# Cross-attention of a two-layer decoder: another order of the transfers in the one DMA queue

### Which function is being tuned?

```python
qh = (x @ Wq + bq).reshape(B, Tq, H, HD)        # H = 16 heads of HD = 8
kh = (ctx @ Wk + bk).reshape(B, Tk, H, HD)
vh = (ctx @ Wv + bv).reshape(B, Tk, H, HD)
logits = einsum('bqhd,bkhd->bhqk', qh, kh) / sqrt(HD)     # layer 0: causal mask
out = einsum('bhqk,bkhd->bqhd', softmax(logits), vh).reshape(B, Tq, D)
x = layernorm(x + out @ Wo + bo)
```

### Which lines change?

In the cross-attention the program of the DMA queue for one group is put in another order. Before: residual, collecting of sums and values, the reciprocals' round trip, store, q pieces, k pieces, load. After: load, residual, collecting, q pieces, round trip, k pieces, store. The load of group n + 2 stands at the head of the same step, and waits for the context transposes of group n, the last readers of the buffer, instead of those of group n + 1. No other engine's program is changed.

```diff
             def group(i, u):
                 n = 2 * i + u
+                if not (isinstance(n, int) and n >= GROUPS - 2):
+                    sp.wait_ge(cT_ps, 2 * n + 2)
+                    sp.sem_inc(passed, 1)
+                    load(n + 2, u)
                 if positive(n):
                     load_residual(n - 1)
                     place_o(n - 1, *prev_group(i, u))
+                if not is_last(n):
+                    place_q(n + 1, *next_group(i, u))
                 if positive(n):
                     spread_recs(n - 1)
+                if not is_last(n):
+                    place_k(n + 1, *next_group(i, u))
                 if positive(n - 1):
                     store(n - 2)
-                if not is_last(n):
-                    place_q(n + 1, *next_group(i, u))
-                    place_k(n + 1, *next_group(i, u))
-                if not (isinstance(n, int) and n >= GROUPS - 2):
-                    sp.wait_ge(cT_ps, 2 * n + 4)
-                    sp.sem_inc(passed, 1)
-                    load(n + 2, u)
```

### Where does the old version spend its time?

The page is one execution under the profiler, slowest core; times in us unless marked ns, Lnnn a source line. Parts: engine busy times, 40 slices in busy tenths (PEclk is TensorE's granted clock), DMA queues, the critical chain, the costliest instruction groups (busy, mean ns, idle before and its releaser), DMA issues. The chain is left out here.

```text
span 2055.3 us, 41358 instructions
## 1 busy us (share of the span) xinstructions
PE 1484.5 (72%) x15285; PEld 983.2 (48%) x15285; DVE 1297.9 (63%) x3068; ACT 810.0 (39%) x1170; POOL 717.0 (35%) x635
## 2 busy tenths in 40 slices
PE   3897288676847364689888888888456666662998
PEld 2665144343427242366666665655334334342665
DVE  5887256565647532578778778787335556563675
ACT  1332155443411111456556555555144444440331
POOL 4678102222333110234454454454300232222465
PEclk9999589888775555899999999999678778885998
DMA  1122444556425303223122122120236655642222
GB/s 41 57 80 64 88 75 108 104 105 116 109 67 159 108 3 80 37 44 42 32 52 42 32 53 42 22 43 1 68 50 118 107 97 106 98 95 80 72 88 66
DMA packets 204946, 146.70 MB, mean 71 GB/s; under 512 B 18724, under 2 KB 177667, under 8 KB 204772
## 3 DMA queue, kind: packets, MB, share of 16 engines
q1 hardware_dynamic: 204260, 143.43, 33.4%
q0 software_dynamic: 512, 0.85, 0.2%
HBM read 70.51 MB, written 26.74 MB: 47 GB/s over the span
## 5 line engine op out<-in xcount | busy, mean ns | idle before, releaser
L1926 POOL TENSOR_TENSOR l_attn_p_lo<-l_attn_prob,l_attn_p_hi 64x1024 f16<-64x1024 f32 x64 | 182.5, 2852 | 388.2 <-ACT l_attn_p_hi L2024 388.2
L537 DVE TRANSPOSE_TENSOR_REDUCE l_xattn_mt<-l_xattn_score 128x32 f32<-128x1024 f32 x128 | 158.7, 1240 | 212.3 <-PE l_xattn_score L685 211.3
L492 ACT ACTIVATE l_xattn_prob<-l_xattn_score 128x1024 f32<-128x1024 f32 x128 | 130.9, 1023 | 242.8 <-PE l_xattn_score L700 242.8
L428 POOL TENSOR_SCALAR l_xattn_var_eps<-l_xattn_mv 128x8 f32<-128x8 f32 x16 | 4.0, 251 | 477.8 <-DVE l_xattn_mv L582 477.8
L685 PE MATMUL l_xattn_score<-q_st,k_st 128*64 128x256 f16 x1024 | 95.2, 316 | 81.2 <-DMA k_st<-l_xattn_k_lo 62.5
L2209 PE MATMUL l_attn_bank<-l_attn_wv,l_attn_xT 128*128 128x512 f32 x256 | 132.4, 599 | 1.7 <-issue 1.2
L2280 PE MATMUL l_attn_extra<-l_attn_wo,l_attn_oT 128*128 128x128 f32 x1024 | 131.1, 282 | 3.2 <-ACT l_attn_oT L2005 2.1
L2015 ACT ACTIVATE l_attn_prob<-l_attn_score 128x1024 f32<-128x1024 f32 x64 | 65.6, 1024 | 171.3 <-PE l_attn_score L2242 171.3
L2280 PEld LDWEIGHTS l_attn_extra<-l_attn_wo,l_attn_oT 128*128 128x128 f32 x1024 | 122.0, 194 | 19.2 <-issue 16.0
L2258 PE MATMUL l_attn_score<-l_attn_v_hi,l_attn_p_hi 128*128 128x65 f16 x896 | 90.6, 196 | 55.9 <-issue 46.4
L2024 ACT ACTIVATE l_attn_p_hi<-l_attn_score 64x1024 f16<-64x1024 f32 x128 | 130.2, 1018 | 1.5
(11 more groups left out here) (355 smaller groups left out, 3853.0 us busy)
## 6 DMA issues: line engine op xcount, KB each, us to landing
l_xattn_x<-after_l_attn SPq DMA_DIRECT2D x16, 512.0 KB
l_xattn_c<-in_ctx_dram SPq DMA_DIRECT2D x16, 512.0 KB, 11.1
q_st<-l_xattn_q_hi SPq DMA_DIRECT2D x128, 64.0 KB
k_st<-l_xattn_k_hi SPq DMA_DIRECT2D x32, 256.0 KB, 7.6
l_xattn_x_res<-after_l_attn SPq DMA_DIRECT2D x16, 512.0 KB, 11.6
l_xattn_num<-l_xattn_av SPq DMA_DIRECT2D x32, 256.0 KB
l_xattn_rec<-l_xattn_recs SPq DMA_DIRECT2D x64, 128.0 KB
after_l_xattn<-l_xattn_y SPq DMA_DIRECT2D x16, 512.0 KB, 4.5
```

Source lines behind the costliest of these rows:

```text
L492: nc.scalar.activation(prob[:, t2, :], score[t2][:, :, :].rearrange("p a c -> p (a c)"), ACT.Exp)\
L537: nc.vector.tensor_reduce(mt[:, :], score[t2][:, :, :].rearrange("p a (c q) -> p (a c) q", q=32), AX.X, ALU.max, apply_transpose=True).the ...
L1926: nc.gpsimd.tensor_tensor(p_lo[64:128, t2, :, 1, :], prob[64:128, t2, :, :], p_hi[64:128, t2, :, 1, :], ALU.subtract).then_inc(p_lo1_ok, 1)
```

### How long did it take before?

| | before |
|---|---|
| device time, median of 3 runs | 2059.55 us (2057.19 to 2065.66) |
| span of the profiled execution | 2055.3 us |
| TensorE matmul busy | 1484.5 us, 72% |
| VectorE busy | 1297.9 us, 63% |
| ScalarE busy | 810.0 us, 39% |
| GpSimd busy | 717.0 us, 35% |
| cross-attention of layer 0, from first to last scores | 255 to 585 us |
| cross-attention of layer 1, from first to last scores | up to 1847 us |

### Did it help?

Slower: a run takes 0.66% more time than it did.

| | before | after |
|---|---|---|
| device time, median of 12 runs | 2065.05 us (2052.65 to 2070.07) | 2076.42 us (2067.86 to 2090.44) |
| ratio of the means to before | 1 | 1.0066, 95% interval 1.0042 to 1.009 |
| the profiled execution, span | 2055.3 us | 2066.1 us (device time 2067.86 us) |
| VectorE busy | 1297.9 us | 1285.4 us |
| TensorE matmul busy | 1484.5 us | 1439.6 us |

What follows compares the result with a forecast made beforehand. The prediction took a chain through the one DMA queue to bound both cross-attention layers; about 3.5 us saved at each of twelve boundaries, 42 us, was to give 2017 us, range 1980 to 2064.

Steps and rivals of the forecast that it cites:

- the late store: In the DMA queue's cross-attention step: the store, being one issue, costs the path nearly nothing.
- a gain of 42 us: Cross-attention layers: about 3.5 us less waiting at each of twelve group boundaries, 42 us in all.
- twelve boundaries: Boundaries with both a round trip and a next group: six in each cross-attention layer.
- the wait moves from the k pieces to the division: At group boundaries: the division waits about 6 us, 9 at most; the wait shrinks by about 3.5 us.
- The issue of the q pieces: In the DMA queue: 9.1 us of issue move from behind the reciprocals' round trip to ahead of it.
- The round trip itself: Reciprocals' trip in the DMA queue: only shifted, with spreading issued until about 458.5 us instead of 449.4.
- The spreading was taken to land some 3 us before: Ahead of VectorE's division: spreading landing some 3 us early would cut the division's wait from 9 us to about 6.
- The 9.7 us of work: On VectorE, from division to idle stretch: 9.7 us, putting the next row maximum at about 468.8 instead of 472.2.
- the first groups' waits: TensorE's wait for k at each cross-attention layer's first group, 16.3 us among each layer's total, stays.
- the k pieces landing in time: At the boundary: k pieces go out from about 458.5 us instead of 459.7 and land before the next row maximum.
- the load's place costs nearly nothing: In the DMA queue: the earlier load costs nearly nothing, keeping its place between the k pieces and the residual.
- The strongest way to the other side: At each boundary: spreading lands 13 us later instead of 9, k still waits; 3 us lost, 2095 us; slower: 0.21.

### Why was the prediction wrong?

The prediction was 2017 us (1980 to 2064) and faster; measured were 2076.42 us against 2065.05 us before, 0.7% slower. Two steps of it failed, and the runs tell them apart: the late store, which was to cost nothing, made the kernel slower by some 15 us, and a gain of 42 us, the larger part of the miss, did not come.

**The main cause of the slowdown is the store at the end of the step.** The prediction said that the store, being one issue, costs the path nearly nothing. That step failed. Three pairs of kernels differ in the store's place alone, at the end of the step or directly behind the reciprocals' round trip (to DRAM, and spread from there over the partitions), with the load first in all of them. With all q pieces ahead of the round trip, as in the change, the ratio to the kernel before was 1.0066 (1.0042 to 1.009) with the store last and 0.9994 (0.9964 to 1.0024) with it put back: some 0.7%, or 15 us. With half of the q pieces ahead it was 1.0077 (1.0032 to 1.0122) against 0.9886 (0.9814 to 0.9958), and with none ahead 1.0113 (1.0072 to 1.0154) against 1.003 (0.9985 to 1.0075), where the intervals just touch.

The hold is in VectorE's sum with the residual: it writes the buffer that the store reads, so it has to wait until the store of an earlier group has landed. Issued behind the q and the k pieces, the store comes late, and it also took 7.6 us (median) from issue to landing, against 4.8 us with the store put back. In the changed kernel the sum waited 24.5 us for the store in 10 groups, where there was no such wait before; with no q pieces ahead, and so no wait of the division to hide behind, it was 128.6 us.

How the 15 us of the change come about is shown in part only. The profiled executions, 2066.1 us and 2050.2 us with the store put back, differ by 15.9 us. From the division to the next group's first row maximum, where the sum stands, the twelve boundaries took 142.4 against 138.5 us, only 3.9 us more, since with the store put back the sum waited 18.9 us for TensorE instead of 6.5. The division's waits there were 13.1 us longer with the store last (122.2 against 109.1 us). In both kernels the last piece of the spreading was issued 5.7 us after VectorE was ready for the division (means); the division ran 4.5 us behind that with the store last, and 3.4 us with it put back. But the first boundary of each layer has no store in either kernel, and shows this difference too (4.5 against 3.5 us, 5.5 against 4.7). So it is not shown that the longer landing comes from the store's place. Nor does an early store help everywhere: ahead of the q pieces, where SyncE's wait for the normalisation (57.7 us) comes ahead of the round trip, the kernel was at 1.0128 without any wait for the store.

**The gain of 42 us did not come because the division's wait was mis-sized.** The forecast was that the wait moves from the k pieces to the division and gets shorter by about 3.5 us at each of twelve boundaries between groups. The mechanism was right: k's wait went at all twelve, and the division took it over. The size was off. About 6 us were forecast per boundary, 9 at most. In the changed kernel the twelve divisions waited 122.2 us, 10.2 on average (8.6 to 11.8); with the store put back 109.1 us, 9.1 on average. In the kernel before, VectorE had stood idle before the first row maxima behind the same twelve boundaries for 102.1 us, 8.5 on average. A wait of 8.5 us was exchanged for one of 9 to 10. The timed runs agree: with the store directly behind the round trip and the load first, the kernel was at 0.9994 (0.9964 to 1.0024) with all q pieces ahead of the round trip and at 1.003 (0.9985 to 1.0075) with none, where 2% were forecast. These are the terms, as means over the twelve boundaries, read from the timelines of the DMA queue and VectorE against the moment when VectorE was ready for the division:

- The issue of the q pieces was to move the round trip by 9.1 us. It moved by 8.5 us: the first issue came 2.4 us ahead of VectorE instead of 10.9.
- The round trip itself was taken to keep its length, a term put at nothing. From its first issue to the first issue of the spreading, which waits for the reciprocals to land in DRAM, it took 5.2 us instead of 3.0. SyncE's waits for this landing show it, in the kernel before and in the changed one:

```profile
SPq L373 <- DMA l_xattn_recs<-l_xattn_sums: 23.5, 16, 3.2
SPq L373 <- DMA l_xattn_recs<-l_xattn_sums: 51.1, 16, 5.0
```

- The spreading was taken to land some 3 us before the division asked for it. In the kernel before, VectorE came to the division 5.0 us after the last issue of the spreading. At the end of a layer, where no piece is in the queue, the division ran 2.9 us after that issue (603.43 to 606.31 us). By that, some 2 us were spare, and less than 1 us in the group from which the forecast was read. Behind the q pieces the landing took longer than that as well: the division ran 4.5 us after the last issue.
- Together: 8.5 and 2.2 us later, and 4.5 us to land where 5.0 had been at hand, give the 10.2 us instead of 6. The group from which the forecast was read hides the second term: there the round trip took 4.40 us to the spreading before already, and 3.91 in the changed kernel.
- The 9.7 us of work from the division to the next group's first maximum were taken to stay. They became 11.9 us, and were still 11.5 with the store put back, so it is not mainly the store. The idle stretch now lies ahead of this work, and in that same group of the causal layer TensorE restarts there, at 463 to 470 us, at 0.59 of its clock.

What came back in part was not forecast: VectorE was ready for the division 23.7 us after its group's first maximum instead of 26.3, as the idle stretch, and the slow restart, no longer lie just at that maximum (in that group the granted clock between 470 and 480 us was 0.55 before and 1.00 in the changed kernel). In sum a group took 45.8 us from first maximum to first maximum instead of 44.6 (44.1 with the store put back); the forecast was 3.5 us less.

What held: twelve boundaries, the first groups' waits, and the k pieces landing in time. That the load's place costs nearly nothing is compatible with the load moved alone, 1.003 (0.9985 to 1.0075), but not settled by it. The load does not stand in the way of a gain: with the load first, half of the q pieces ahead of the round trip and the store behind it, the kernel took 0.9886 (0.9814 to 0.9958) of the time before. There the division waited 55.7 us in both layers instead of 139.5 us, and the row maxima 151.4 us for the scores instead of 211.3 us before.

The strongest way to the other side that the prediction named was a spreading that has to cross the q traffic and lands later, with k still late. Its first half came; k was not late, and the store was not named.

### What carries over to other kernels?

In a queue that issues in order, what goes ahead delays everything behind it by its own issue time, and in this kernel it also made the transfers behind it land later. So ask for each transfer that is pushed back which engine takes it next and how long it had been there, and give a round trip, which waits for a landing halfway, a longer time as a term of its own. Take such sizes from all groups: the one group that was read here was not like the others. A store counts as well: whoever writes its buffer next waits for it, and with one buffer that can be on the path. A hold that hides behind another shows its size only when the other is taken away, so undo the parts of a change singly and in pairs before one of them is called harmless.

### What was not expected of the hardware?

Issue itself was the largest term. The twelve q pieces of 64 KB took the queue's engine 9.1 us, about 0.7 us each at its steady pace, and that is what moved the round trip. The Trainium skill says in "DMA: Bandwidth & Descriptors", section "Issuing engines are not separate DMA queues", that the time to initiate a transfer is usually small relative to the transfer itself; here it was not small: a transfer of 32 KB of the reciprocals took 0.59 us to issue, of 1.9 us (medians) from the start of its issue to its landing.

The transfers in the queue also slowed the round trip beyond their issue. With the q pieces ahead, the median from issue to landing of the reciprocals in DRAM was 2.5 us instead of 1.9 (5.6 at most), and SyncE's wait for them went from 23.5 to 51.1 us over 16 groups; with half of the q pieces ahead it was 34.7 us.

The issue of a large transfer can itself be long. In the changed kernel the store, the load of x and the load of the context, 512 KB each, follow directly on one another in the last three loads of each layer, and the issue of the third took 4.37 to 6.03 us. With the store put back behind the round trip it took 0.53 to 0.81 us. The kernel before had the same at another place: there the residual, also 512 KB, came third, directly behind the two loads, and took 3.34 to 11.23 us to issue in each of the groups where it did. What this costs the kernel was not tried.
